# Cross-attention with stationary values, two heads in the array's columns

### Which function is being tuned?

```python
xn, ln = layernorm(ctx), layernorm(layernorm(x))
q = ln @ Wq.T
kv = concatenate([xn @ Wkv.T, ln @ Wlkv.T], axis=1)      # 512 keys
q, k, v = split into 4 heads of 64
attn = softmax(where(mask, (rmsnorm(q) * 64**-0.5) @ rmsnorm(k).T, -max))
x = x + (attn @ v) @ Wo.T + bo
x = x + light_ffn(layernorm(x)) + routed_heavy_ffn(layernorm(x))
```

### What does the change do?

The value matmuls swap their operands: the 64 value columns of a head are stationary, the transposed probabilities of both query tiles (256 columns) move, and two heads write the two halves of the output's partitions. The output comes out transposed, so the output transposes go. The sum of a row is taken by ScalarE with the exponential; DVE inverts it, and GpSimd multiplies the probabilities by it ahead of their transposes. The units are renumbered (head pair, query tile, head of the pair), the score pairs stand with a projection between each two, and the order of all engines' programs changes.

```diff
             def scores(t, u0):
-                for k in {0: ("qT", "kT0"), 2: ("kT1",)}.get(u0, ()):
+                for k in {0: ("qT", "kT0"), 4: ("kT1",)}.get(u0, ()):
...
-                    qt, h = divmod(u, HEADS)
+                    c, qt, odd = u // 4, u // 2 % 2, u % 2
...
-                for k in range(KT):
-                    last = pe.matmul(o_bank[:, h * (DH + 1):(h + 1) * (DH + 1)], probT[:, u % 4, k, :],
-                                     v_aug[p][:, k, h, :], start=(k == 0), stop=(k == KT - 1))
+            def weighted_values(t, c, p):
+                pe.wait_ge(pt_even, 4 * t + 2 * c + 3)
+                pe.wait_ge(pt_odd, 4 * t + 2 * c + 3)
+                if c == 0:
...
+                    pe.wait_ge(rd["oT"], t + 1)
                 for k in range(KT):
+                    for odd in range(2):
+                        h = 2 * c + odd
+                        last = pe.matmul(o_bank[DH * odd:DH * odd + DH, c * N:(c + 1) * N],
+                                         v_tok[p][:, k, h * DH:(h + 1) * DH], probT[:, h, k, :],
+                                         start=(k == 0), stop=(k == KT - 1))
...
-            def o_transposes(t, dst):
...
# TensorE, one step
                 scores(t, 2)
+                project_ctx(f, (0,))
+                scores(t, 4)
+                project_ctx(f, (1,))
+                scores(t, 6)
                 prob_transposes(t, 0)
-                scores(t, 4)
-                project_ctx(f, (0,))
-                scores(t, 6)
                 prob_transposes(t, 1)
-                project_ctx(f, (1,))
+                project_v(f, ("kT0", t + 1))
+                prob_transposes(t, 2)
+                prob_transposes(t, 3)
+                if more:
+                    front_transposes(n, ("v01", f + 1), ("kv0", f + 1))
                 weighted_values(t, 0, p)
-                attend(t, p, range(2, 5))
+                prob_transposes(t, 4)
                 prob_transposes(t, 5)
-                project_v(f, ("kT0", t + 1))
-                weighted_values(t, 4, p)
-                attend(t, p, (6,))
+                q_transposes(f)
+                k_transposes(f, 0, ("lnT", n + 1) if more else ("v01", f + 1))
+                prob_transposes(t, 6)
                 prob_transposes(t, 7)
                 if more:
-                    front_transposes(n, ("v01", f + 1), ("kv0", f + 1))
-                weighted_values(t, 6, p)
-                weighted_values(t, 7, p)
-                q_transposes(f)
-                k_transposes(f, 0, ("lnT", n + 1) if more else ("v01", f + 1))
-                o_transposes(t, kind_bank["oT"])
-                if more:
                     project_qk(n, 0, ("cT", n + 1))
+                weighted_values(t, 1, p)
                 k_transposes(f, 1, ("qT", f + 1))
                 out_projection(t, kind_bank["y"])
...
# DVE
+            def inverse_sums(t, u0):
+                dve.wait_ge(e_done, 8 * t + u0 + 2)
+                dve.reciprocal(rden[:, u0:u0 + 2], den[:, u0:u0 + 2]).then_inc(rden_s, 1)
...
# DVE, one step
-                mask_and_min(t, range(2, 4), p)
-                probT_even(t, 0)
-                mask_and_min(t, range(4, 6), p)
+                mask_and_min(t, (2, 3), p)
+                inverse_sums(t, 0)
                 square_sums_lat(f)
+                mask_and_min(t, (4, 5), p)
+                inverse_sums(t, 2)
                 mask_and_min(t, (6, 7), p)
+                inverse_sums(t, 4)
+                square_sums_ctx(f)
                 if more:
                     moments(n, p, th)
-                probT_even(t, 2)
-                square_sums_ctx(f)
+                inverse_sums(t, 6)
+                probT_even(t, 0)
                 scale_lat(f)
-                probT_even(t, 4)
-                normalise_out(t, 0)
                 if more:
                     normalise(n, p)
+                probT_even(t, 2)
                 latent_values(f, 1 - p)
...
-                probT_even(t, 6)
+                probT_even(t, 4)
...
-                normalise_out(t, 1)
+                probT_even(t, 6)
                 qT_low(f)
-                oT_low(t, kind_bank["oT"])
                 kT_low(f, 0)
-                kT_low(f, 1)
                 if more:
                     ctx_high(n)
+                oT_low(t)
+                kT_low(f, 1)
...
# ScalarE
-                    act.activation(prob[:, u, :], prob[:, u, :], ACT.Exp, bias=mn[:, u:u + 1], scale=-1.0
-                                   ).then_inc(p_ready, 1)
+                    act.activation(prob[:, u, :], prob[:, u, :], ACT.Exp, bias=mn[:, u:u + 1], scale=-1.0,
+                                   accum_out=den[:, u:u + 1]).then_inc(e_done, 1)
...
# GpSimd
+            def scale_probs(t, u0):
+                pool.wait_ge(rden_s, 4 * t + u0 // 2 + 1)
+                pool.sem_inc(turn_p)
+                for u in (u0, u0 + 1):
+                    pool.tensor_scalar(prob[:, u, :], prob[:, u, :], rden[:, u:u + 1], 1.0, ALU.mult, ALU.mult
+                                       ).then_inc(p_ready, 1)
...
                 f, n = t + 1, t + 2
+                scale_probs(t, 0)
                 inverse_norms(f, True)
+                scale_probs(t, 2)
+                scale_probs(t, 4)
+                inverse_norms(f, False)
                 if more:
                     inverse_std(n)
-                inverse_norms(f, False)
+                scale_probs(t, 6)
                 scale_ctx(f)
```

More of the change, by code:

```diff
@@ L112, in build @@
         rr = sb("rr", [P, 6 * HEADS])
-        v_aug = [sb(f"v_aug{p}", [P, KT, HEADS, DH + 1]) for p in range(2)]
+        v_tok = [sb(f"v_tok{p}", [P, KT, D]) for p in range(2)]
         maskb = [sb(f"maskb{p}", [P, KEYS]) for p in range(2)]
@@ L116, in build @@
         mn = sb("mn", [P, TT * HEADS])
-        probT = sb("probT", [P, 4, KT, P])
-        rden = sb("rden", [P, HEADS])
+        probT = sb("probT", [P, HEADS, KT, N])
+        den = sb("den", [P, TT * HEADS])
+        rden = sb("rden", [P, TT * HEADS])
         vtmp = sb("vtmp", [P, 2, TT])
-        o_n = sb("o_n", [P, TT, D])
         oT_hi = sb("oT_hi", [P, 2, N], F32R)
@@ L135, in build @@
         kT_hi, kT_lo = zT_hi, zT_lo
-        probT_flat = probT[:, :, :, :].rearrange("p a b c -> p (a b c)")
+        probT_flat = probT[:, :, :, :].rearrange("p h k q -> p (h k q)")
         hv = [probT_flat[:, i * 4 * D:(i + 1) * 4 * D].rearrange("p (a d) -> p a d", a=4) for i in range(2)]
@@ L173, in build @@
         w1_scaled, w_hi_s, w_lo_s = sem("w1_scaled"), sem("w_hi_s"), sem("w_lo_s")
-        kinds = ("qk0", "qk1", "v01", "kv0", "kv1", "lnT", "cT", "qT", "kT0", "oT", "kT1", "y")
-        ps = {k: sem(k + "_ps") for k in kinds}
-        rd = {k: sem(k + "_sb") for k in kinds}
+        kinds = ("qk0", "qk1", "v01", "kv0", "kv1", "lnT", "cT", "qT", "kT0", "none", "kT1", "y")
+        ps = {k: sem(k + "_ps") for k in kinds if k != "none"}
+        rd = {k: sem(k + "_sb") for k in (*ps, "oT")}
         hi_s = {k: sem(k + "_hi_s") for k in ("qT", "kT0", "kT1", "oT")}
@@ L185, in build @@
         mask_ready, xbo_ready = sem("mask_ready"), sem("xbo_ready")
-        s_ps, s_masked, p_ready = sem("s_ps"), sem("s_masked"), sem("p_ready")
+        s_ps, s_masked, e_done, rden_s, p_ready = (sem(k) for k in ("s_ps", "s_masked", "e_done", "rden_s", "p_ready"))
         pt_ps = sem("pt_ps")
         pt_even, pt_odd = sem("pt_even"), sem("pt_odd")
-        pv_done, o_rcp, o_sb = sem("pv_done"), sem("o_rcp"), sem("o_sb")
+        pv_done = sem("pv_done")
         x2_read, mv2_ready, x2_stats, x2_kept, zr_ready, zr_step = (sem(k) for k in (
@@ L206, in build @@
         pt_bank = [bank[5], bank[6]]
-        kind_bank["oT"], kind_bank["y"] = pt_bank
         o_bank = bank[7]
+        kind_bank["y"] = pt_bank[1]
         x_t = x.rearrange("b (j p) d -> p (b j) d", p=P)
@@ L333, in scores @@
             def scores(t, u0):
-                for k in {0: ("qT", "kT0"), 2: ("kT1",)}.get(u0, ()):
+                for k in {0: ("qT", "kT0"), 4: ("kT1",)}.get(u0, ()):
                     pe.wait_ge(rd[k], t + 1)
                 for u in (u0, u0 + 1):
-                    qt, h = divmod(u, HEADS)
+                    c, qt, odd = u // 4, u // 2 % 2, u % 2
                     pe.wait_ge(s_masked, 8 * t + u + 1)
-                    r = slice(DH * (h % 2), DH * (h % 2) + DH)
+                    r = slice(DH * odd, DH * odd + DH)
                     q = slice(qt * P, (qt + 1) * P)
-                    split_products(s_bank[h % 2][:, :], [(qT_hi[r, h // 2, q], qT_lo[r, h // 2, q],
-                                                          kT_hi[r, h // 2, :], kT_lo[r, h // 2, :])]).then_inc(s_ps, 1)
+                    split_products(s_bank[odd][:, :], [(qT_hi[r, c, q], qT_lo[r, c, q],
+                                                        kT_hi[r, c, :], kT_lo[r, c, :])]).then_inc(s_ps, 1)
             def prob_transposes(t, u):
@@ L352, in prob_transposes @@
```

(112 more changed lines are left out.)

### What did one profiled run look like?

How to read it: one execution, slowest core, us unless ns; L and a number is a source line. 1 busy time by engine, 2 the same in 40 slices (tenths; PEclk the granted TensorE clock), 3 DMA queues, 4 the chain that set the end, 5 groups by cost and what they waited for, 6 DMA issues and landing times.

```text
span 682.9 us, 13257 instructions
## 1 busy us (share of the span) xinstructions
PE 650.6 (95%) x4404; PEld 551.6 (81%) x4404; DVE 513.5 (75%) x1350; ACT 370.1 (54%) x676; POOL 258.9 (38%) x277
## 2 busy tenths in 40 slices
PE   1699999999999999999999999989999999999997
PEld 0468778788797797887987978878989989999996
DVE  4666887889788888887887888676798975574554
ACT  3367664645655656556456565454655445444442
POOL 2654947545447356455464564403110110110100
PEclk9989999999999999999999999999999999999999
DMA  8200000000000000000000000000000001000001
GB/s 316 88 1 28 1 28 27 1 27 16 11 27 0 27 27 0 27 27 0 27 0 27 0 0 0 1 1 1 1 1 1 0 31 63 32 6 25 31 19 43
DMA packets 15656, 16.90 MB, mean 25 GB/s; under 512 B 784, under 2 KB 14608, under 8 KB 15632
## 3 DMA queue, kind: packets, MB, share of 16 engines
q1 hardware_dynamic: 15344, 15.99, 7.0%
q10 hardware_dynamic: 288, 0.60, 0.3%
HBM read 12.40 MB, written 4.19 MB: 24 GB/s over the span
## 4 chain that ended last, share of the span: by engine, by line
PE 87%; issue 2%; DVE 2%; POOL 2%; ACT 1%; DVEq 0%; POOLq 0%; ACTq 0%
PE bank L264 22%; PE bank L363 15%; PE bank L486 15%; PE bank L470 14%; PE bank L351 7%; PE bank L311 2%; PE bank L310 2%; PE bank L330 2%; PE bank L309 1%; PE bank L378 1%; PE bank L459 1%; PE bank L312 1%; PE bank L313 1%; PE bank L320 1%; POOL w_lo L1239 1%
## 5 line engine op out<-in xcount | busy, mean ns | idle before, releaser
L363 PE MATMUL bank<-v_aug,probT 128*128 128x65 f32 x1024 | 127.4, 270 | 1.1 <-DVE probT L635 0.5
L363 PEld LDWEIGHTS bank<-v_aug,probT 128*128 128x128 f32 x1024 | 124.3, 191 | 3.5 <-issue 1.0
L1023 ACT ACTIVATE prob<-prob,mn 128x512 f32<-128x512 f32 x128 | 85.5, 715 | 41.2 <-DVE mn L628 41.2
L628 DVE CUSTOM_DVE_ANT_0 prob<-bank,maskb 128x512 f32<-128x512 f32 x128 | 83.2, 687 | 29.5 <-PE bank L264 28.3
L1113 ACT ACTIVATE prob<-bank,vecs_sb 128x512 f32<-128x512 f32 x72 | 49.5, 688 | 86.7 <-PE bank L470 86.2
L786 DVE TENSOR_TENSOR h_lo<-prob,h_hi 128x512 fp32r<-128x512 f32 x72 | 56.7, 789 | 48.6 <-ACT h_hi L1118 47.3
L1030 ACT COPY probT<-bank 128x512 f32<-128x512 f32 x64 | 37.3, 583 | 86.1 <-PE bank L351 86.1
L486 PE MATMUL bank<-w_hi,h_hi 128*128 128x256 f32 x288 | 82.1, 285 | 0.5 <-ACT h_hi L1118 0.5
L486 PE MATMUL bank<-w_lo,h_hi 128*128 128x256 f32 x288 | 80.4, 279 | 0.0
L486 PE MATMUL bank<-w_hi,h_lo 128*128 128x256 f32 x288 | 80.3, 279 | 0.0
L351 PE MATMUL bank<-vecs_sb,prob 128*128 128x128 f32 x512 | 79.3, 276 | 0.0
(11 more groups left out here) (162 smaller groups left out, 1526.6 us busy)
## 6 DMA issues: line engine op xcount, KB each, us to landing
x_all<-in_x SPq DMA_DIRECT2D x16, 256.0 KB, 2.6
out<-x_all SPq DMA_DIRECT2D x7, 512.0 KB, 2.9
c_in<-in_ctx_in SPq DMA_DIRECT2D x16, 192.0 KB, 2.9
x_all<-in_w SPq DMA_DIRECT2D x2, 1152.0 KB, 12.4
sq<-in_w_lat SPq DMA_DIRECT2D x1, 768.0 KB, 7.6
row_b<-in_rows ACTq DMA_DIRECT2D x1, 512.0 KB, 6.0
prob<-in_w_ctx SPq DMA_DIRECT2D x1, 512.0 KB, 8.3
mask_all<-in_mask SPq DMA_DIRECT2D x1, 512.0 KB, 9.3
```

Of the source, the lines that this page charges most:

```text
L363: last = pe.matmul(o_bank[:, h * (DH + 1):(h + 1) * (DH + 1)], probT[:, u % 4, k, :], v_aug[p][:, k, h, :], start=(k == 0), stop=(k == KT ...
L628: dve.tensor_tensor_reduce(prob[:, u, :], s_bank[u % 2][:, :], maskb[p][:, :], 1.0, BIG, ALU.add, ALU.min, mn[:, u:u + 1]).then_inc(s_mask ...
L1023: act.activation(prob[:, u, :], prob[:, u, :], ACT.Exp, bias=mn[:, u:u + 1], scale=-1.0).then_inc(p_ready, 1)
```

### How long did it take before?

| what | before |
|---|---|
| time, median of 3 runs | 688.98 us (688.73 to 690.29) |
| span of the profiled execution | 682.9 us |
| TensorE matmuls (PE) busy | 650.6 us, 95% |
| weight loads (PEld) busy | 551.6 us, 81% |
| VectorE (DVE) busy | 513.5 us, 75% |
| ScalarE (ACT) busy | 370.1 us, 54% |
| GpSimd (POOL) busy | 258.9 us, 38% |
| share of TensorE in the chain that ended last | 87% |
| value matmuls, line 363: busy, instructions | 127.4 us, 1024 |
| probability transposes, line 351: busy, instructions | 79.3 us, 512 |

### Did it help?

Change in run time: +24.8%.

The changed kernel takes 858.69 us (median of 4 runs, 858.28 to 859.0); the kernel before took 689.36 us beside it. The estimated ratio is 1.2485, 95% interval 1.2432 to 1.2538 (the two medians alone give 1.2456): 169 us slower. The profiled execution has a span of 857.2 us (682.9 before).

What follows compares the result with a forecast made beforehand. TensorE bounded the 27.1 us step before; afterwards a longer chain through the other engines was to make it about 31.5 us. 14 steps times 4.4 us add some 63 us: 752 us predicted, range 710 to 792.

Steps and rivals of the forecast that it cites:

- a step of 31.5 us: Middle of the sixteen batches: one step was to lengthen from 27.1 us to about 31.5 us.
- the front transposes start at 19 us: Within a step: they start when normalisation ends, at 19 us, hardly earlier than the 19.7 us before.
- 11 us of work: TensorE after the front transposes start: about 11 us, with four probability transposes and both value blocks, against 7.4 before.
- 1 to 2 us of waiting: Between last value block and projection: TensorE waits some 1 to 2 us for latent split and output's two copies.
- the second part: The step from the front transposes' start on: about 11 us of TensorE work plus 1 to 2 us of waiting.
- the sum: Step timeline: first scaling 5.0 us, scalings and inversions to 15.4, deviations 17, normalisation 19; the whole step about 31.5.
- TensorE sets the pace before: Middle batches of the kernel before: TensorE bounds the 27.1 us step, busy 95% of the span.
- its own work falls to about 23 us a step: TensorE's work per step falls to about 23 us; the step was not expected to follow it.
- The two value blocks: Weighted values on TensorE: 6.7 us per step before, estimated 3.8 us with values stationary if the column halves overlap.
- a longer chain through DVE and GpSimd: Other engines' order: six GpSimd scalings and both norm inversions precede the inverse deviations that DVE's normalisation awaits; until 15.4 us.
- the inverse deviations: GpSimd's result that DVE's normalisation awaits: expected 17 us into the step, behind six scalings and both inversions.
- the strongest rival: GpSimd's scalings take half the estimate, value blocks 1 us each, waits overlap: step 25.5 us, 665 us; faster: 0.14.

### Why was the prediction wrong in size and right in direction?

The main cause of the 169 us is the new order of the in-order programs, not the new instructions: the same instructions in another order on TensorE, DVE and ScalarE took 713.9 us (below: the reordered kernel), 1.039 of the kernel before instead of 1.249. In the order of the change TensorE stands idle 12.8 us of the 40.2 us of the step looked at, in four waits of 2.1, 6.6, 1.7 and 2.4 us. The longest is that of the front transposes, which turn the normalised rows of the batch two steps ahead. The value block behind them in TensorE's program could not use that time, because DVE copies the third unit's probabilities, which the block needs, only behind its normalisation (a unit is one head and one query tile). So both programs had to change: DVE's order mended alone gave 847.3 us, TensorE's and ScalarE's alone 835.4.

The prediction had a step of 31.5 us: the front transposes start at 19 us, then 11 us of work and 1 to 2 us of waiting follow. The step that failed most is the second part: 17.3 and 17.8 us followed in two steps looked at, because the waits were 4.2 us and because TensorE ran part of the work at a lower clock, which the sum had at nothing. Point by point:

- That TensorE sets the pace before, and that its own work falls to about 23 us a step: right but for 1 us. The two value blocks take 1.88 us each at full clock, 3.8 us a step as estimated, against 6.7 before; in the reordered kernel TensorE is busy 24.1 us a step. The 16 instructions of a block show 379 ns each, like a pass of 512 columns, and start 0.12 us apart, where passes of 512 columns start 0.23 us apart. The Trainium skill, TensorEngine Tiling (Array Packing), Key Properties, says that different tiles can load weights and multiply in parallel; by that rule the two halves overlap, and these 0.12 us agree with it but do not prove it, since the output projection's full-width passes of 256 columns start 0.12 us apart too and no run took the halves apart.
- That a longer chain through DVE and GpSimd would hold the front transposes: right, and the chain was the one named, six scalings and both inversions of norms ahead of the inverse deviations. Those came 17.8 us into the step (17 predicted; 16.4 in the step before), and the scalings took 0.69 us each, 5.5 us a step (6 to 6.5 predicted).
- That the front transposes start at 19 us, "hardly earlier than before": too early. They started at 22.4 us (334.30 - 311.93), and at 21.0 in the step before, whose first scores ran at full clock where these ran at 0.56 of it. The sum ended with the normalisation and overlooked a second condition: their bank first has to be emptied of the latent values, a copy that DVE does only after the normalisation and one more copy, 1.3 us. And the normalisation took 3.2 us, not 2: its first two instructions ran beside GpSimd's scalings and the third beside GpSimd's scaling of the keys, at 0.80, 0.74 and 1.02 us instead of 0.40, 0.37 and 0.30. With both copies ahead of the normalisation the front transposes started at 20.3 us and the kernel took 847.3 us, so in that order the second condition was worth no more than 11 of the 169 us. The Trainium skill, SBUF — State Buffer, Who interferes with whom, says that a DVE tensor_scalar in a two-port mode and a GpSimd instruction exclude each other for a whole instruction. The trace agrees as far as it goes: in the reordered kernel with the scalings cut to one column only the first of the three was slow, at 1.01 us, beside the scaling of the keys. In which mode DVE ran, no row shows. The kernel before could have warned of the slower normalisation. There one of the six ran beside the same scaling of the keys and took 1.17 us, so the normalisation took 2.5 us:

```profile
220.74 1.17 DVE L580 TENSOR_SCALAR ln<-x_all,mv,rstd 128x256 f32 x1
```

- That "about 11 us" of TensorE's work and "1 to 2 us of waiting" follow: this step failed. In the step looked at 17.8 us followed, 5.3 more than the 12.5. The waits were named but priced too low: 1.7 us for the latent split, whose second half GpSimd finished at 343.88, and 2.4 us for the output's two copies. The last comes from ScalarE's program, where the output's copy stands behind the query copy, which in turn waits for the key transposes behind the value block. In the ScalarE timeline of the changed kernel, the output's copy is the last of the three, and the output projection waits for it and for DVE's step after it:

```profile
348.16 0.58 ACT L971 COPY qk<-bank 128x512 f32<-128x512 f32 x1 [5.28 <-PE bank L330]
348.64 0.60 ACT L972 ACTIVATE sq<-bank 128x512 f32<-128x512 f32 x1
349.13 0.59 ACT L994 CAST oT_hi<-bank 128x512 fp32r<-128x512 f32 x1
```

- That the clock stays up: assumed without being said, and false. Behind the wait of 6.6 us the next 5.1 us of work ran at a granted clock of 0.54, near the level of 1.2 GHz. The front transposes and the value block took 5.2 us there, and 3.0 us at full clock in the reordered kernel; without these 2.2 us the work that follows is 11.5 us, so the 11 of the sum were about right. With the waits filled with idle matmuls the clock stayed up and the kernel took 830.1 us: some 29 us of the loss, 2.6 us a step.
- The sum: a step of 31.5 us was predicted, 39.2 us measured. 14 steps times 7.7 us are 108 us, which is the distance from 752 to 859. (The prediction's own product is a little off: 14 times 4.4 us are 61.6 us, not 63.) Of the 7.7 us some 2.7 lie ahead of the front transposes' start, in the mean of the two steps, and 5 behind it.

The scalings on GpSimd, the strongest rival, have a part but a small one: with them cut to one column, which leaves most probabilities undivided, the kernel took 834.2 us in the order of the change; in the better order they are worth 2.5% (1.039 to 1.014 of the kernel before). What the last 1.4% consists of was read from the trace only (waits of 1.5 us for a copy by DVE, 1.2 us for the normalised rows, 0.8 us ahead of the query projection) and not tested further. The moves of the reordered kernel were not tried one by one either, apart from the two halves. What setting the score pairs apart is worth was not tried by itself.

### What carries over to other kernels?

When the bounding engine's work shrinks, ask of each instruction in its new program what it waits for, down to the bank it writes, and whether ready work stands behind it; then ask the same of the engine that would release it. Work that stands behind a wait is not yet ready work: here the value block behind the front transposes waited for a copy that stood behind the same normalisation. An order is a property of all programs together: mending one half moved the wait elsewhere and gave 11 or 23 us, mending both gave 145. And price a long wait on TensorE at more than its length, by the slower work that follows it.

### What did the hardware show that was not expected?

- In the changed kernel's step the granted clock averaged 0.58 in the stretch of the long wait (6.70 us) and 0.54 in the 5.10 us of work after it. After a wait of 2.1 us the next transposes still had 1.00. After one of 2.4 us the output projection ran at full speed, but the first 3.57 us of the next step's scores and projection had 0.56; a step earlier the same scores, behind a wait of the same length, ran at full speed. The steps alternate between 38.8 and 39.7 us. With the waits filled by idle matmuls, and the clock at 1.00, they no longer do: each takes 36.6 us.
- Single normalising instructions of DVE took two to three times as long beside GpSimd's work: 0.80 us instead of 0.40 beside its scaling of the probabilities, 1.02 instead of 0.30 beside its scaling of the keys. GpSimd's scalings lost little: 0.70 us each beside them (1.39 us for two), and 0.67 us each some four to six microseconds earlier (2.69 us for four).
